# Query rows of the second and third attention layer written to DRAM by SyncE's queue instead of ScalarE's

## What was changed

For units of the second and third layer (`first(u)` is true in the first layer) the two transfers of `write_q` are issued on SyncE's queue, between `move_o` and the wait for `q_out`, after a wait for ScalarE's copies. ScalarE issues the write only for units of the first layer. The transfers themselves, their sizes and the semaphores that they raise are the same.

```diff
@@ -532,6 +532,9 @@
                         move_o(sp, u - 2, o_in)
                     j = u + 2
                     if j < units:
+                        if not first(j):
+                            sp.wait_ge(qr_copied, 2 * (j + 1))
+                            write_q(sp, j)
                         sp.wait_ge(q_out[j % 2], Q_OUT * (j // 2 + 1))
                         if j < Q_RING:
 
@@ -764,7 +767,8 @@
                         if u + 2 == 0:
                             act.wait_ge(zeros_stored, 16 * Q_RING)
                         act.wait_ge(qr_copied, 2 * (u + 3))
-                        write_q(act, u + 2)
+                        if first(u + 2):
+                            write_q(act, u + 2)
```

## What the kernel has to compute

```python
def _interact(x, wq, wv, wr):
    b, f, e = x.shape
    d = e // H
    q = jnp.einsum('bfe,oe->bfo', x, wq).reshape(b, f, H, d)
    v = jnp.einsum('bfe,oe->bfo', x, wv).reshape(b, f, H, d)
    scores = jnp.einsum('bihd,bjhd->bhij', q, q) / d ** 0.5
    attn = jax.nn.softmax(scores, axis=-1)
    out = jnp.einsum('bhij,bjhd->bihd', attn, v).reshape(b, f, e)
    return jax.nn.relu(out + jnp.einsum('bfe,oe->bfo', x, wr))
...
all_input = jnp.concatenate([dense_part, sparse_part], axis=1).reshape(b, -1)
linear_out = all_input @ lin_w.T + lin_b
dnn_out = _dnn(all_input, (dnn_w0, dnn_w1, dnn_w2), (dnn_b0, dnn_b1, dnn_b2))
dnn_out = dnn_out @ dnn_out_w.T + dnn_out_b
att = all_input.reshape(b, -1, E)
for i in range(ATT_LAYERS):
    att = _interact(att, att_wq[i], att_wv[i], att_wr[i])
att_out = _dnn(att.reshape(b, -1), ...)
att_out = att_out @ att_dnn_out_w.T + att_dnn_out_b
return jax.nn.sigmoid(linear_out + dnn_out + att_out).squeeze()
```

## Baseline

| what | value |
|---|---|
| time, median of 3 runs | 583.65 us (581.98 to 586.91) |
| time of the profiled execution | 583.75 us |
| its span, slowest core (others from 570.4) | 582.0 us |
| PE (TensorE matmul) busy | 497.7 us (86%) |
| DVE (VectorE) busy | 388.2 us (67%) |
| ACT (ScalarE) busy | 356.4 us (61%) |
| POOL (GpSimd) busy | 262.0 us (45%) |
| SyncE's DMA queue (q1): share of the 16 DMA engines | 39.9% |
| ScalarE's DMA queue (q10): the same | 4.6% |

### Profiler output for the unedited kernel

The page is one execution under the profiler, slowest core; times in us unless marked ns, Lnnn a source line. Parts: engine busy times, 40 slices in busy tenths (PEclk is TensorE's granted clock), DMA queues, the critical chain, the costliest instruction groups (busy, mean ns, idle before and its releaser), DMA issues. The chain is left out here.

```text
span 582.0 us, 16969 instructions; the slowest of 8 cores (570.4 to 582.0 us)
## 1 busy us (share of the span) xinstructions
PE 497.7 (86%) x6988; PEld 437.5 (75%) x6988; DVE 388.2 (67%) x535; ACT 356.4 (61%) x594; POOL 262.0 (45%) x259
## 2 busy tenths in 40 slices
PE   0477887788797999999999999993798998999996
PEld 0366766677686878887888878782788998899995
DVE  4543585676676877777887878765986878444440
ACT  2444465556676778687878777765744359444443
POOL 5534575778464675766676676763220000000000
PEclk9997898989998999999999999996789999999999
DMA  6465455556564464656554444520099965682000
GB/s 128 66 112 102 95 124 129 112 113 145 112 149 105 102 155 113 142 124 126 143 118 122 101 116 93 121 72 19 18 303 369 237 150 220 212 331 91 2 0 1
DMA packets 88902, 74.08 MB, mean 127 GB/s; under 512 B 62663, under 2 KB 76744, under 8 KB 86840
## 3 DMA queue, kind: packets, MB, share of 16 engines
q1 hardware_dynamic: 79048, 58.93, 39.9%
q0 software_dynamic: 2384, 6.15, 5.5%
q10 hardware_dynamic: 7392, 7.91, 4.6%
HBM read 47.96 MB, written 8.07 MB: 96 GB/s over the span
## 5 line engine op out<-in xcount | busy, mean ns | idle before, releaser
L348 POOL TENSOR_TENSOR m_diag<-m,minus_diag 117x468 fp32r<-117x468 f32 x152 | 163.5, 1085 | 118.7 <-DVE m L673 116.7
L563 PE MATMUL psS<-q_heads,q_bd 128*117 128x156 f32 x1032 | 176.1, 307 | 16.3 <-ACT e_sb L731 8.4
L563 PEld LDWEIGHTS psS<-q_heads,q_bd 128*117 128x117 f32 x1032 | 155.1, 185 | 27.0 <-ACT e_sb L731 12.5
L673 DVE TENSOR_REDUCE m<-psS 117x12 f32<-117x468 f32 x172 | 106.6, 625 | 79.1 <-PE psS L563 74.0
L993 PE MATMUL ps<-xT,w_part 128*128 128x256 f32 x960 | 126.5, 292 | 15.3 <-DVE w_part L921 12.7
L993 PEld LDWEIGHTS ps<-xT,w_part 128*128 128x128 f32 x960 | 121.2, 197 | 20.8 <-DVE w_part L921 13.4
L731 ACT ACTIVATE e_sb<-psS 117x468 f32<-117x468 f32 x172 | 92.3, 564 | 60.2 <-PE psS L572 36.2
L572 PE MATMUL psS<-m_diag,ones_block 117*117 117x468 f32 x172 | 83.4, 485 | 8.6 <-POOL m_diag L348 8.0
L917 ACT ACTIVATE w_part<-w_ring 128x1280 fp32r<-128x1280 f32 x32 | 40.6, 1270 | 62.3 <-PE ps L993 54.1
L921 DVE TENSOR_TENSOR w_part<-w_ring,w_part 128x1280 fp32r<-128x1280 f32 x32 | 47.7, 1491 | 45.6 <-ACT w_part L917 45.3
L599 PEld LDWEIGHTS psO<-e_sb,v_sb 117*32 117x32 f32 x4128 | 48.1, 111 | 27.6 <-issue 25.1
(11 more groups left out here) (67 smaller groups left out, 407.2 us busy)
## 6 DMA issues: line engine op xcount, KB each, us to landing
q_heads<-q_rows SPq DMA_DIRECT2D x132, 78.0 KB
w_ring<-in_att_w SPq DMA_DIRECT2D x8, 1280.0 KB, 9.5
q_rows<-qr ACTq DMA_DIRECT2D x66, 117.0 KB
q_bd<-q_rows SPq DMA_DIRECT2D x99, 78.0 KB
w_ring<-in_dnn_w SPq DMA_DIRECT2D x6, 1280.0 KB, 15.7
o_dense<-o_back SPq DMA_DIRECT2D x186, 39.0 KB
w_ring<-in_dnn_w SPq DMA_DIRECT2D x10, 256.0 KB, 4.1
w_ring<-x SPq DMA_DIRECT2D x9, 234.0 KB
```

Of the source, the lines that this page charges most:

```text
L348: engine.tensor_tensor(m_diag[:, b % RING], m[:, b % RING, :].unsqueeze(2).to_broadcast([T, HEADS, F]), minus_diag[0:T, :].unsqueeze(1).to ...
L563: last = nc.tensor.matmul(psS[0:T, b % RING, j * HC:(j + 1) * HC], q_bd[u % Q_RING][:, hf, g].rearrange("p s f -> p (s f)"), q_heads[u % Q ...
L673: nc.vector.tensor_reduce(m[:, b % RING, :], psS[0:T, b % RING, 0:HALF * HC].rearrange("p (h f) -> p h f", h=HEADS), AX_X, ALU.max).then_i ...
```

## Expected

It took the matmul engine as busiest, with SyncE's nearly full queue setting the changed turn: 1.3 us more on 22 turns, 29 us, less perhaps 4 us of lead, plus some for slower landing: about +27, 611 us, range 592 to 630.

## On the chip

The kernel now needs 8.1% more time.

With the change the kernel takes 630.26 us (628.26 to 632.52, 4 runs) against 582.88 us (581.98 to 586.91, 4 runs): a ratio of 1.0806, 95% interval 1.0756 to 1.0856. It is slower by about 47 us.

The account below looks back on a forecast made before the run.

Parts of the forecast that it names:

- The bound where the change acts: Second and third layer: matmul engine busiest, SyncE's in-order queue close behind, 8.97 us of a 10.17 us turn taken, 1.2 idle.
- What the change adds: On SyncE's queue, issuing the write and waiting until it lands before the reads: 1.3 us more per turn, 29 us on 22.
- about 2.5 us for issue and landing: Write at 20.3 to first read at 22.8, at the kernel's start; no less expected in later layers, making a turn 11.5 us.
- the lead of the reads over the scores: Query reads run ahead of the scores that use them, so the first microseconds of delay vanish: perhaps 4 us, by estimate.
- What the change takes off ScalarE: Two issues, 0.85 us a turn, at most 21 us over 22 units; mostly cover for other waits, as ScalarE isn't the bound.
- The way to the other side: Idle 1.2 us per turn and the reads' lead absorb the landing, ScalarE's lost stall shows: about 570 us; faster 0.06.

## Afterwards

### Why the prediction had the cause right and the size too small

The main cause of the 47 us is that SyncE's queue, which is in order and was already at work 9 of every 10 us, now waits with nothing to do until the write of query rows that it has just issued has landed, because the next thing it issues are the reads of these rows. With the same write on the same queue but ahead of the six moves of attention output, so that the moves fill that wait, the kernel took 592.76 us (ratio 1.0147) instead of 630.26 us (1.0806): the uncovered wait is worth (1.0806 - 1.0147) x 583 = 38 of the 47 us. The other 9 us (4 to 14 by the interval) stay while the write is on this queue; two more issues in each turn and two fewer on ScalarE are in them, and no run separates the two.

The length of this queue's turn carries the account through all kernels. Averaged over the eight cores and 20 turns it was 10.00 us before and 12.19 us with the change, 10.20 with the write ahead of the moves, 10.64 with the write left on ScalarE and a wait for the moves to land, and 10.76 with the change and four moves instead of six. On 22 turns that makes +48, +4 and +14 us against the kernel before, and -31 us against the changed one; measured were +47, +9, +15 and -32.

- *The bound where the change acts*: the prediction took SyncE's queue to be nearly full, 8.97 of 10.17 us in the turn that it read. Right: over 20 turns and eight cores its issues took 88% of the time before. Once changed, the queue is the bound: leaving out two of its six moves shortened the kernel by 31.6 us.
- *What the change adds*: issue and landing of the write between moves and reads. Right, and shown from both sides: covering the wait removed most of the loss, and a wait for the moves to land, put into the kernel before with the write left on ScalarE, brought 598.64 us against 583.43.
- *The step that was mis-sized*: "about 2.5 us for issue and landing", read at the start of the kernel, which the prediction took for the only place where reads follow a write at once. In the changed kernel it took 2.72 to 4.63 us, 3.34 on average over 22 turns. That is 0.84 us more per turn, 18 us on 22. And the start was not the only place: in the first layer of the kernel before, the reads waited for the landing four more times (rows below this list). A smaller error sat in the turn: one of 10.17 us was read, the mean is 9.95, another 0.2 x 22 = 5 us. So the turn became 12.2 us instead of 11.5, and 2.25 us more than before instead of 1.3. For the lead of the reads over the scores the prediction took off 4 us; the spans of the two profiled cores grew 5 us less than 22 turns of 2.25 us make, but that the lead hid them is not shown. The prediction was 611 us with a range of 592 to 630; the time lies at its upper edge, a quarter of a microsecond beyond.
- *What the change takes off ScalarE*: the prediction gave it little worth, because ScalarE wasn't the bound. The runs fit that: before, ScalarE's exponentials waited 14.1 us behind the copies and the write (160 to 375 us, 15 times); with the write on SyncE's queue ahead of the moves it was 1.0 us, once, and that kernel is not faster than the one before. A small gain could be hidden in its 9 us.
- *The way to the other side*, a landing absorbed by 1.2 us of idle time, fell short because issue and landing, 3.34 us, are longer than that. Idle time did absorb a part of a shorter wait: the waits for the moves to land, 1.53 us on average, made the turn only 0.64 us longer.

The landings that the prediction passed over, in the kernel before: two writes on ScalarE's queue and the reads that waited for them on SyncE's.

```profile
28.33 0.79 ACTq L261 DMA_DIRECT2D q_rows<-qr  x2
32.19 1.94 SPq L270 DMA_DIRECT2D q_bd<-q_rows  x3
...
42.12 0.79 ACTq L261 DMA_DIRECT2D q_rows<-qr  x2
45.96 1.99 SPq L270 DMA_DIRECT2D q_bd<-q_rows  x3
```

From the start of the write to the first read these took 3.86 and 3.84 us, and two later ones in that layer (writes at 86.28 and 154.86 us) 2.67 and 2.82. The mean of the four is 3.30 us. With it a turn would have been priced at 8.97 + 3.30 = 12.3 us, and the kernel at about 626 us: 2.1 us more than 10.17 on each of 22 turns, less the 4 us of lead (an estimate from these rows). So the size could have been read before.

The Trainium skill, page "DMA: Bandwidth & Descriptors", section "Anatomy of one DMA — SWDGE (gpsimd) path", puts the fixed cost of a DMA at about 2.0 us, most of it the confirmation that the last byte has landed. This queue isn't GpSimd's, but the shortest case in the changed kernel comes near: 2.72 us from the start of the write to the first read, of which 1.04 us is the two issues and 1.68 us the rest of the landing; the longest on that core took 1.9 us more. The section "Rules for kernel authors" of that page of the Trainium skill says, for overlapping a DMA with compute, to issue it early and wait on its semaphore late; the kernel with the write ahead of the moves does that within one turn, and its trace shows no wait between moves and reads.

### What to carry to other kernels

Before moving a DMA to another queue, write down that queue's turn: its issues, its waits, and what is left idle. If the next instruction on the queue waits for the transfer just issued, the whole landing joins the turn, less what was left idle, unless other issues of the queue can go in between. Price the landing from all the places in the trace where a queue waits for one, with their spread, and not from one place. Where none is under the load of the stage, give the range its long side.

### What was not expected

The landing has a narrow lowest value and a long tail. In the 176 turns (22 on each of eight cores) of the changed kernel in which SyncE's queue issues the write, 90 took 2.71 to 2.84 us from write to first read, the others 3.01 to 4.66 us. The moves have such a tail too: where the reads were made to wait for them, the first read came 1.34 to 1.37 us after the last issue in 121 of 176 turns, and up to 3.32 us after it in the others. Two of the six moves less ahead of the write left the mean on the profiled core at 3.28 us, and two of the long landings in the kernel before came before any move was issued (at 28.33 and 42.12 us; the first move starts at 70.68). So the moves' data isn't the main reason; what is stays open.

TensorE's granted clock fell where it waits for queries: busy time, granted clock and DMA share of the core in the attention layers, first before, then after.

```profile
170.00:380.00 210.00, 196.80 (x3589) 169.67 (x3587) 162.48 (x232) 160.73 (x294) 137.30 (x130) 0.99 0.52 120
```

```profile
168.00:425.00 257.00, 216.60 (x3657) 184.96 (x3657) 163.88 (x235) 165.13 (x295) 137.61 (x131) 0.91 0.44 99
```

The columns are the stretch, its length, busy time of PE, PEld, DVE, ACT and POOL with their instructions, the granted clock, the DMA share and GB/s. PE is busy 20 us more, of which about 4 go with the 68 more matmuls of the longer stretch. Its timeline in the changed kernel shows one such place:

```profile
313.21 0.87 PE L566 MATMUL psS<-q_heads,q_bd 128*117 128x156 f32 x2 [3.96 <-DMA q_heads<-q_rows]
...
314.27 1.76 PE L566 MATMUL psS<-q_heads,q_bd 128*117 128x156 f32 x6
...
319.58 0.96 PE L566 MATMUL psS<-q_heads,q_bd 128*117 128x156 f32 x6
```

After a wait of 3.96 us, six matmuls take 1.76 us, and five microseconds later 0.96. The granted clock was 0.50 from 313 to 318 us, the lower of its two levels (1.2 and 2.4 GHz), and 0.97 from 318 to 330. The longer busy time of PE doesn't add to the 47 us: SyncE's queue sets the turn, and in 220 us it waited only 2.6 us for anything but the write. That was read from the trace; the clock wasn't tried by itself. With the same write ahead of the moves, so that its wait was covered, the clock was back at 0.99.
